# Two pieces of a Newton root and one routing product at other places in an early-fusion transformer block

### Which function is being tuned?

```python
h = _L0_tok_ref(x, ...)                       # (16, 196, 128), layer norm inside
h = jnp.concatenate([h, txt], axis=1)         # (16, 324, 128)
h = h + attn(_layernorm(h))
h = h + ffn(_layernorm(h))

# attn: 8 heads of 16
q = xpos(X @ Wq)
k = group_norm(xpos(X @ Wk), gn_weight, gn_bias, H)   # rsqrt(var + eps) of each head of each token
v = X @ Wv
q = q * sigmoid(q)
out = relu((q k^T * decay_matrix(S)) v + X)

# ffn
logits = xf @ gate_w.T                        # the best of 8 experts
h = silu(xf @ w1[e].T) * (xf @ w3[e].T)
y = h @ w2[e].T + gelu(xf @ sw1.T) @ sw2.T    # routed and shared part
```

### What was edited?

In the step, VectorE's `newton` is cut in two pieces behind its first instruction instead of four: instructions 1 to 4 before the first residual, 5 to 7 behind the third mask. In the tail, VectorE runs `slots(0)` behind the taking of the logits and the first mask of image 14 instead of before both, and TensorE runs `hidden(0, 1)` behind the first output product of image 14 (`mix(14, 0)`).

```diff
@@ TensorE, tail
             rank(0)
             gates(12)
             scores(14, 0)
-            hidden(0, 1)
             mix_input(14, 0)
             scores(14, 1)
             mix(14, 0)
+            hidden(0, 1)
             hidden(0, 2)
             mix_input(14, 1)
             scores(14, 2)
@@ VectorE, step
                 if at(0):
                     tok_offset(n)
                 if at(2):
-                    newton(n - 2, 1, 4)
+                    newton(n - 2, 1, 5)
                 if at(3):
                     residual(n - 3, 0)
-                if at(2):
-                    newton(n - 2, 4, 5)
                 if at(1):
                     rotate(n - 1, 0)
-                if at(2):
-                    newton(n - 2, 5, 6)
                 if at(3):
                     mask(n - 3, 2)
                 if at(2):
-                    newton(n - 2, 6, 8)
+                    newton(n - 2, 5, 8)
                 if at(1):
                     rotate(n - 1, 1)
@@ VectorE, tail
             key_sum(15)
             key_mean(15)
-            slots(0)
             take_logits(12)
             mask(14, 0)
+            slots(0)
             ln2_moments(13)
             key_square_sum(15)
```

### What did one profiled run look like?

One profiled execution on the slowest core, in us unless ns is written; L12 is line 12 of the kernel. 1 busy time (PEld: TensorE's weight loads), 2 busy tenths in 40 slices (PEclk: granted clock), 3 DMA queues, 4 the chain that ended last, 5 costly groups with the idle time before them and its releaser, 6 DMA issues. The chain is left out here.

```text
span 472.2 us, 13300 instructions
## 1 busy us (share of the span) xinstructions
PE 427.0 (90%) x4174; PEld 331.8 (70%) x4175; DVE 267.7 (57%) x905; ACT 229.9 (49%) x562; POOL 292.1 (62%) x346
## 2 busy tenths in 40 slices
PE   3578899999999999998899999999999999999990
PEld 2455556666666665654446766778999999999990
DVE  1237999999999699999855551101333333333330
ACT  2445667777777477775453433243323332233320
POOL 4347656667676566676433667731777777776771
PEclk9668999999999799999779999999999999999996
DMA  8941002323333032111102329433787888888830
GB/s 299 351 142 55 20 11 76 103 78 103 103 82 101 18 98 74 52 30 52 52 16 55 107 83 297 129 87 80 233 263 239 275 249 264 252 259 246 262 102 0
DMA packets 48502, 63.76 MB, mean 135 GB/s; under 512 B 6278, under 2 KB 37512, under 8 KB 48322
## 3 DMA queue, kind: packets, MB, share of 16 engines
q1 hardware_dynamic: 43778, 54.32, 38.0%
q0 software_dynamic: 4384, 8.06, 5.5%
q10 hardware_dynamic: 288, 0.70, 0.4%
HBM read 49.11 MB, written 12.27 MB: 130 GB/s over the span
## 5 line engine op out<-in xcount | busy, mean ns | idle before, releaser
L664 POOL DMA_INDIRECT out<-work,token_buf x48 | 48.9, 1019 | 22.3 <-issue 19.8
L655 POOL DMA_INDIRECT work<-base_rows,token_buf x48 | 49.0, 1022 | 17.0 <-issue 13.5
L1532 DVE TENSOR_TENSOR work<-quad,const_sb 98x784 f32<-98x784 f32 (+1 forms) x48 | 50.5, 1052 | 7.6 <-PE quad L1083 7.4
L994 PE MATMUL bank<-x_sb,patch_w_sb 128*128 128x196 f32 x180 | 49.2, 375 | 6.1 <-DMA patch_w_sb<-in_patch_w 6.1
L1430 PE MATMUL quad<-w_sb,x_sb 128*128 x384 | 50.8, 275 | 0.0
L1413 PE MATMUL bank<-row_t,w_sb 128*128 128x128 f32 x384 | 50.8, 275 | 0.0
L607 POOL DMA_INDIRECT sorted_rows<-packed,slot_of x41 | 40.0, 976 | 16.0 <-issue 12.4
L1430 PEld LDWEIGHTS quad<-w_sb,x_sb 128*128 128x128 f32 x384 | 46.7, 192 | 0.2 <-issue 0.2
L1413 PEld LDWEIGHTS bank<-row_t,w_sb 128*128 128x128 f32 x384 | 46.7, 192 | 0.0
L952 ACT ACTIVATE row_t<-bank 128x128 f32<-128x128 f32 x48 | 13.3, 278 | 68.0 <-PE bank L1400 68.0
L1037 PE MATMUL bank<-qkv_w_sb,xin_t 128*128 128x384 f32 x96 | 43.6, 539 | 2.6 <-ACT xin_t L780 1.4
(11 more groups left out here) (154 smaller groups left out, 938.1 us busy)
## 6 DMA issues: line engine op xcount, KB each, us to landing
w_sb<-in_w SPq DMA_DIRECT2D x48, 512.0 KB
x_sb<-in_x SPq DMA_DIRECT2D x15, 588.0 KB, 4.3
token_buf<-sorted_rows SPq DMA_DIRECT2D x48, 66.0 KB
rows<-base_rows SPq DMA_DIRECT2D x10, 256.0 KB, 4.4
base_rows<-rows SPq DMA_DIRECT2D x10, 256.0 KB, 3.6
w_sb<-in_w SPq DMA_DIRECT2D x1, 2048.0 KB, 9.2
base_rows<-rows SPq DMA_DIRECT2D x16, 98.0 KB
base_rows<-rows SPq DMA_DIRECT2D x16, 64.0 KB
```

The lines of the kernel that those rows point to most:

```text
L655: nc.gpsimd.indirect_dma_start(out=base_c[:, off % 4, :], out_offset=None, in_=base_rows, in_offset=bass.IndirectOffsetOnAxis(ap=id_of(off ...
L664: nc.gpsimd.indirect_dma_start(out=out_rows, out_offset=bass.IndirectOffsetOnAxis(ap=id_of(off), axis=0), in_=fin_c[:, off % 4, :], in_off ...
L994: mm = nc.tensor.matmul(patch_ps(i), patch_w_sb[:, k, :], x_sb[:, i % 3, k, :], start=(k == 0), stop=(k == KC - 1))
L1532: nc.vector.tensor_tensor(probs[0:w, t % 2, :, 0:w].rearrange("p (r e) n -> p r e n", e=2), score_ps(t), const("causal")[0:w, 0:w].unsquee ...
```

### How long did it take before?

| | before |
|---|---|
| median of 3 runs | 474.3 us (472.26 to 479.98) |
| the profiled execution | 474.09 us, span 472.2 us |
| TensorE busy | 427.0 us (90%) |
| GpSimd busy | 292.1 us (62%) |
| VectorE busy | 267.7 us (57%) |
| ScalarE busy | 229.9 us (49%) |
| 100 to 150 us: TensorE, VectorE, GpSimd busy | 48.29, 46.84, 34.20 us; granted clock 1.00 |
| 200 to 250 us: TensorE, VectorE, GpSimd busy | 44.40, 39.68, 26.25 us; granted clock 0.90 |

### Faster or slower?

Run time went down by 1.1%.

| | before | after |
|---|---|---|
| median | 474.78 us (4 runs) | 469.2 us (4 runs, 467.74 to 469.43) |
| ratio, 95% interval | | 0.989 (0.985 to 0.994) |
| span of the profiled execution | 472.2 us | 467.3 us |
| TensorE, VectorE busy | 427.0, 267.7 us | 423.6, 260.9 us |
| granted clock, mean of the span | 0.951 | 0.969 |

The kernel is 1.1% faster. The forecast was 472.2 us in a range of 469.0 to 475.3, so the time lies at its lower edge. Between executions of the kernel before the time varies widely (469.2 to 480.5 in all); the comparisons leave executions out that they mark as disturbed.

A forecast was written before the change was run, and what follows sets the result against it. The prediction took TensorE to set the image step and to be busy from the tail's third scores on. It summed 0.3 us from steps and 1.8 from the tail to 2.1 us less: 472.2 us, range 469.0 to 475.3.

The forecast's parts named there:

- The square's wait: Image step, VectorE: the key root's second square, behind the mask, waits only for GpSimd's next product; VectorE gains some 0.3 us.
- As tensor sets the step: Image steps: TensorE reaches the first scores last, so VectorE's gain yields only 0 to 0.05 us for each of twelve.
- The tail, 1.8 us: Tail: mask and slots come earlier, TensorE idles twice by about 0.9 us instead of once 1.87; counted gain 1.8 us.
- The forecast's gain at the full clock: Tail: should the clock stay up, image 14's third scores start near 238.8 instead of 241.52, a gain of 2.8 us.
- the 2.07 us of the shared product: Tail, kernel before: the shared product's two matmuls take 2.07 us at the lower clock, against 1.12 earlier.
- The gain carries through: Tail: TensorE is busy from image 14's third scores to the end, so the gain, counted as 1.8 us, remains.
- The way to slower: Tail: slots come at 237.2, both shared products follow at the low clock (4.1 us); with later key work 475.5 us.

### Why was the prediction right in its direction and wrong in its parts?

The forecast was 2.1 us less: 0.3 from the image steps and 1.8 from the tail. Measured were 5.6 us less (474.78 to 469.2), and the parts are the other way round. That the time still fell within the range, 0.2 us from its edge, is luck: most of the forecast gain was to come from the tail, whose move alone gave none.

**The main cause is the move of the root in the image steps.** With that move alone the kernel took 469.0 us, beside 472.8 for the kernel before (ratio 0.993, interval 0.989 to 0.997). With the tail's move alone it took 473.5 us (ratio 1.002, 0.997 to 1.007). The second square behind the mask gave alone 471.0 us beside 474.4 (0.995, 0.992 to 0.998). The fifth root instruction ahead of the residual gave 472.2 beside 474.4 (0.998, 0.994 to 1.002), which by itself is not told from no effect. The unchanged kernel, timed against itself, gave a ratio of 1.012 (1.002 to 1.023), so ratios this near to 1 do not suffice alone; the rows of the traces bear them out for some 2 us. VectorE masks the attention state once for each image, and from the first to the 14th of these masks the root's move alone took 168.22 us. The kernel in the old order with two added transposes a step on TensorE, which has the usual step of the kernel before (13.03 us) and no low clock there either, took 170.26, which is 2.04 us more.

**The square's wait: right.** The forecast said that behind the mask the square waits only for the next GpSimd product and that VectorE gains 0.3 us a step. The square takes 0.25 us instead of 0.78, and the second rotation starts 0.34 us earlier in the step (8.11 us behind the start of the step's first mask instead of 8.45).

**"As tensor sets the step", 0 to 0.05 us for each of twelve, 0.3 in all: this step failed.** The steps at the full clock alone brought 1.88 us in the traced pair. It failed in three ways.

- The way back to TensorE was overlooked. VectorE's last rotation, GpSimd's root of the layer norm, VectorE's offset and the logits come 0.07 us earlier, TensorE's wait for the logits shrinks from 0.16 to 0.08 us, and the step goes from 13.03 to 12.95 us. That is 0.07 to 0.08 us a step, under 1 us in all. The logits are not all of it: with the logits alone taken earlier that wait was gone, and the shorter steps still took 13.06 us, as TensorE then waited at least 0.17 us for the normalised tokens that need the same offset.
- One regular step was taken for all. Where the fifth root instruction starts just behind GpSimd's first product, it takes 1.42 us instead of 0.17, and TensorE idles 0.59 us for the rotation behind it. In the kernel before that made the interval from the second to the third state mask 13.78 us; after, it is 12.96. With the logits taken earlier and the root at its old places, six steps took 13.76 to 13.87 us and the kernel 477.0 us beside 474.4 (ratio 1.011, 0.999 to 1.022). So the old order stood within hundredths of a microsecond of a cost of some 0.75 us a step. The tenth interval, 13.38 us before and 12.95 after, was another longer step, for a cause that was not found.
- The clock was left out of the sum for the steps. In the kernel before a step ran at a granted clock of 0.50 (1.2 GHz, the lower of two levels) from 152.6 to 159.4 us and took 15.86 us. In the traces of the root's move alone and of the whole change, no step between 70 and 215 us did; the whole change has its low stretch earlier, from 49.3 to 52.7 us, in a step of 14.32.

How much of the time hangs on the clock is not settled. Of the 4.9 us between the two traced spans, 3.0 stand where the granted clock differs, and no run shows that the change brought this about. Six steps between 70 and 215 us ran partly at the low clock, in four of the ten traces taken; in four of the six the clock fell about 2 us behind the first of TensorE's two waits, 0.33 to 0.56 us for the mask and 0.16 to 0.20 us for the logits. But in the kernel before the same two waits stand in most steps, and the clock fell in one. In the two other low-clock steps the wait for the logits was 0.08 and 0.09 us, as short as in the changed kernel, and the whole change's own fall at 49.3 us came behind a wait for the mask alone. When the logits were put later again beside the moved root, so that the second wait came back, the kernel took 472.1 us (ratio 0.998, 0.994 to 1.003, against 0.993, 0.989 to 0.997) and its one trace had a low-clock step. When TensorE was given work in its wait for the mask, the one trace had none, but the time was 471.7 us (ratio 0.998), not told from no effect. That the waits lead to the fall is thus a possibility that the runs leave open, not shown.

**The tail, 1.8 us: its times were right, its worth was wrong.** The moves came as forecast: the first mask of image 14 1.75 us earlier against that image's state mask (1.79 instead of 3.54 us behind it; 1.75 forecast), two waits of TensorE of 0.86 and 0.79 us (twice 0.9 forecast). (The forecast's gain at the full clock, 241.52 - 238.8, is 2.7 us and not 2.8.) But the 2.07 us of the shared product, on which the sum stood, belong to that execution's clock and not to the old order: with the root moved and the tail unchanged, TensorE waited the same 1.87 us and the product took 1.13, and in a second trace of the unchanged kernel it took 1.18. Against the tail of the root's move alone the new tail reaches the third scores of image 14 0.37 us earlier (8.02 instead of 8.39 us from the state mask), and 0.09 us is left at the next state mask. "The gain carries through" failed as well. In the traced pair the last two intervals between state masks are 2.8 us shorter, but 1.53 of it lies ahead of the place where the tail's change acts.

**The way to slower** (slots late, both products at the low clock, 475.5 us) half came about: the four matmuls took 3.25 us, partly at the low clock, and the third scores still came earlier than in the old tail.

The Trainium skill, page "SBUF — State Buffer", section "Who interferes with whom", says that a VectorE instruction with two inputs in SBUF contends with a GpSimd instruction that reads SBUF, that the shared ports are an exclusive lock, and that issue order decides who blocks. The traces agree: the same 128x24 instruction took 0.17 us with its start just ahead of that of GpSimd's product and 1.42 us with its start 0.08 us behind it, while the mask, with one input in PSUM, took 1.21 us beside the same products.

### What carries over to other kernels?

Where two engines meet at the same moment, look at all steps of the trace and not at the usual one: an instruction that takes 0.17 us in most steps and 1.42 in one stands at an edge, and moving it away can be worth more than the wait that is seen in every step. A time read from one execution at the lower clock level is no property of the order of work; read the same rows in a second trace before a gain is built on them. An engine that looks full can still be released earlier by a chain through two others: follow what ends its short waits, and then check that the next wait does not grow by as much.

### What did the runs show of the hardware that was not expected?

VectorE's short instruction waited through two GpSimd products that followed each other (1.42 us, to 64.89, where they ended at 64.03 and 64.84) and not only through the one that was running. The second square of a usual step, 0.78 us from 130.15 to 130.93, waited through one only, to 130.89, although GpSimd's next instruction started at 130.85. What makes the difference was not found.

An identical kernel had medians of 478.46 us in four executions and 472.82 us in 25 others on the same chip; the four lie where the slowest of the 25 do. In its two traces the low-clock stretches between 70 and 215 us lie at 152.6 to 159.4 us in one, and at 75.1 to 78.5 and 167.3 to 174.1 us in the other.

The interval that took 13.36 to 13.42 us in five traces with the square ahead of the mask, always the tenth, took 12.95 to 13.03 in the four with the square behind it. What delays it was not found; in the kernel before VectorE idles 0.33 us there for nothing that the profile shows. VectorE's timeline of the kernel before:

```profile
177.29 0.42 DVE L1516 TENSOR_TENSOR rot_a<-bank,const_sb 128x256 f32<-128x256 f32 x1 [0.33 <-issue]
```
